# Sorted mixture-of-experts rows: scattering the blocks' results to token order, with 36 sorted tiles in place of 32

## What was changed

- 36 tiles are sorted and 20 dense: 14 dense tiles run ahead of the blocks and 6 behind them (`TAIL = 3` units of two tiles). The sorted rows need 156 blocks in place of 140.
- Ranking goes in six chunks of 6 tiles in place of four of 8.
- Each row takes along its own number in token order (67 numbers to a row in place of 66). VectorE copies the numbers of a block to integers (`yrow`), and GpSimd scatters a block's results with two indirect DMAs of 128 rows to token order while later blocks run; before, one direct DMA stored them. Rows of the sorted order that no token fills go to places of their own behind the tokens' rows.
- The sorted order is filled beforehand with blank rows copied from an input in device memory, which hold those places; before, with zeros from the on-chip buffer.
- The gathers behind the blocks become one direct DMA to a tile. One tile is turned back after every expert step of the last six dense tiles, in place of every third step.

```diff
@@ -41,18 +41,19 @@
 GS = 32
-ST = 32
+ST = 36
 DT = NT - ST
-CHUNK = 8
+CHUNK = 6
 NCH = ST // CHUNK
...
 NB = -(-((ST * TW * 2 + NPR * (BT - 1)) // BT) // 4) * 4
-ROWW = C + 2
+ROWW = C + 3
 SUBW = 2 * ROWW + 2 * E
+HW = NCH * NPR * CG // (4 * CH0 * 2)
 PWC = H0 + 2 * CH0 * C + 2 * CH0 + 1
-ZF = NB * BT * ROWW // P // NT
+XROWS = -(-NB * BT // (NT * P)) * NT * P
 CAPACITY = float(-(-T * PIX * 5 // (4 * E)))
@@ -84,8 +85,8 @@
     ROWS_OF = dram("scr_rows", [ST, GW, SUB * SUBW])
-    XS = dram("scr_sorted", [NB * BT, ROWW])
-    YS = dram("scr_sorted_out", [NB * BT, C])
+    XS = dram("scr_sorted", [XROWS, ROWW])
+    YT = dram("scr_rows_out", [ST * TW * 2 + XROWS, C])
     PID = dram("scr_pair_of_block", [GW, 2], I32)
@@ -272,7 +275,8 @@
                         if exists(n):
-                            sp.dma_start(XS.rearrange("(p q) c -> p (q c)", p=P)[:, bass.ds(n * ZF, ZF)], zero[:])\
+                            sp.dma_start(blank(XS)[bass.ds(n, 1)].rearrange("o p w -> (o p) w"),
+                                         blank(A["blank_rows"])[bass.ds(n, 1)].rearrange("o p w -> (o p) w"))\
                                 .then_inc(cleared, 16)
@@ -479,9 +480,10 @@
         pos = sbuf(moe0, "position", [GW, ST * SUB * 2], I32)
-        pw = sbuf(moe0, "pair_weights", [GW, ST * SUB * 2, 2])
-        hs = sbuf(moe0, "hidden", [P, 2 * CH0, 2, TW])
-        onehot = hs[0:GW].rearrange("p k a w -> p (k a w)").bitcast(BF16)\
+        pw = sbuf(moe0, "pair_weights", [GW, ST * SUB * 2, 3])
+        hidden_all = sbuf(moe0, "hidden", [P, 2 * CH0, 2, HW])
+        hs = hidden_all[:, :, :, 0:TW]
+        onehot = hidden_all[0:GW].rearrange("p k a w -> p (k a w)").bitcast(BF16)\
             .rearrange("p (c j g) -> p c j g", c=NCH, j=NPR)
@@ -735,6 +737,7 @@
         NU = DT // 2
+        TAIL = 3
         TOP2_STEPS = 17
@@ -823,6 +826,7 @@
             lane = sbuf(ctx, "lane", [GW, 2])
+            own = sbuf(ctx, "own_row", [GW, ST * SUB * 2])
             before = sbuf(ctx, "before", [GW, GW])
@@ -888,6 +892,7 @@
                                                   op0=ALU.add, op1=ALU.mult))
+                    link(dve.tensor_copy(pw[:, :, 2], own[:]))
                     link(dve.tensor_scalar(pw[:, :, 0], signed[:], 0.5, None, ALU.add))
@@ -942,7 +948,8 @@
             ys = sbuf(ctx, "block_out", [P, 2, BT])
-            share = sbuf(ctx, "block_shares", [P, 4, 2, 2])
+            share = sbuf(ctx, "block_shares", [P, 4, 2, 3])
+            yrow = sbuf(ctx, "block_rows_to", [P, 2, 2], I32)
             part = sbuf(ctx, "block_part", [P, 2, 2, C])
@@ -953,15 +960,16 @@
                 sem(ctx, "p4s_" + s) for s in ("pid", "sent", "fixed", "turned", "turned_added"))
-            turn, share_done, xs_done, b_up, b_gelu, b_down, ys_done, back, part_done, yo_done = (
-                sem(ctx, "p4s_" + s) for s in ("turn", "share", "xs", "up", "gelu", "down", "ys", "back", "part", "yo"))
+            turn, share_done, xs_done, b_up, b_gelu, b_down, ys_done, back, part_done, yo_done, yrow_done = (
+                sem(ctx, "p4s_" + s) for s in ("turn", "share", "xs", "up", "gelu", "down", "ys", "back", "part", "yo",
+                                               "yrow"))
             rows_in = [sem(ctx, f"p4s_rows{b}") for b in range(2)]
...
             got = [sem(ctx, f"p4s_got{b}") for b in range(4)]
-            D1 = NU // 2
-            ONE = SUB * SUBW
+            D1 = NU - TAIL
+            ST_ROWS = 2 * TW
             flat = move[:].rearrange("p b t w -> p (b t w)")
@@ -1002,8 +1010,8 @@
 
-                g, r = divmod(16 * (u - D1) + k - 3 - late, 3)
-                return g if r == 0 and 0 <= g < ST - 1 else None
+                g = 2 * E * (u - D1) + k - 3 - late
+                return g if 0 <= g < ST - 1 else None
 
@@ -1020,7 +1028,7 @@
                             at = ROWW * im + C
-                            pool.tensor_copy(rows_[:, :, at:at + 2],
+                            pool.tensor_copy(rows_[:, :, at:at + 3],
                                              pw[:, 16 * j:16 * j + 16, :].rearrange("p (q i) v -> p q i v", i=2)[:, :, im])\
@@ -1035,17 +1043,17 @@
                     for n in range(NB):
-                        pool.wait_ge(yo_done, 2 * n + 2)
-                        pool.dma_start(YS.rearrange("(n p s) c -> n p (s c)", p=P, s=2)[n],
-                                       yo[:, n % 2].rearrange("p s c -> p (s c)")).then_inc(y_out[n % 2], 16)
+                        pool.wait_ge(yrow_done, n + 1)
+                        for s in range(2):
+                            pool.wait_ge(yo_done, 2 * n + s + 1)
+                            pool.indirect_dma_start(YT, bass.IndirectOffsetOnAxis(yrow[:, n % 2, s:s + 1], 0),
+                                                    yo[:, n % 2, s], None).then_inc(y_out[n % 2], 16)
                     for b in range(2):
-                        pool.wait_ge(y_out[b], 16 * NB // 2)
+                        pool.wait_ge(y_out[b], 16 * NB)
                     for k in range(ST):
                         wait(pool, turned, k - 3)
-                        for g in range(SUB * 2):
-                            i = SUB * 2 * k + g
-                            pool.indirect_dma_start(gathered(k)[:, C * g:C * g + C], None, YS,
-                                                    bass.IndirectOffsetOnAxis(pos[:, i:i + 1], 0)).then_inc(got[k % 4], 16)
+                        pool.dma_start(gathered(k), YT[ST_ROWS * k:ST_ROWS * (k + 1)]
+                                       .rearrange("(p g) c -> p (g c)", p=GW)).then_inc(got[k % 4], 16)
 
@@ -1135,7 +1143,7 @@
 
-                        pe.wait_ge(got[g % 4], 16 * SUB * 2 * (g // 4 + 1))
+                        pe.wait_ge(got[g % 4], 16 * (g // 4 + 1))
                         wait(pe, turned_in, g)
@@ -1313,7 +1321,7 @@
                         wait(dve, yo_done, 2 * (n - 3))
-                        dve.tensor_copy(share[:, m % 4], tkb[:, m % 4, :, C:C + 2]).then_inc(share_done, 1)
+                        dve.tensor_copy(share[:, m % 4], tkb[:, m % 4, :, C:C + 3]).then_inc(share_done, 1)
                         for h in range(2):
@@ -1321,7 +1329,8 @@
                         dve.wait_ge(back, n + 1)
-                        wait(dve, y_out[m % 2], 8 * (n - m % 2))
+                        wait(dve, y_out[m % 2], 16 * (n - m % 2))
+                        dve.tensor_copy(yrow[:, m % 2], share[:, m % 4, :, 2]).then_inc(yrow_done, 1)
                         for s in range(2):
@@ -1925,6 +1934,10 @@
     a["pair_code"] = np.array([(E - x) * E + E - y for x, y in pairs], f)
+    blank = zeros(XROWS, ROWW)
+    blank[:, C + 2] = ST * TW * 2 + np.arange(XROWS)
+    a["blank_rows"] = blank
+    a["own_row"] = np.arange(ST * GW * SUB * 2, dtype=f).reshape(ST, GW, SUB * 2).transpose(1, 0, 2).reshape(GW, -1)
     a["lane"] = np.arange(2 * GW, dtype=f).reshape(GW, 2)
```

More of the change, by code:

```diff
@@ L258, in build @@
             ln = Norm(ctx, "ln1", 4, 2)
-            zero = sbuf(ctx, "zero", [P, ZF])
-            zero_set, cleared = sem(ctx, "p1_zero"), sem(ctx, "p1_cleared")
+            cleared = sem(ctx, "p1_cleared")
             consts, eps_set, x_in, added = (sem(ctx, "p1_" + s) for s in ("consts", "eps", "x", "added"))
@@ L265, in build, with blank @@
             with nc.Block() as block:
+                def blank(rows_):
+                    return rows_.rearrange("(n p q) c -> n p (q c)", n=NT, p=P)
                 @block.sync
@@ L296, in _ @@
                     load(1, UNIT - 1)
-                    sp.wait_ge(zero_set, 1)
                     every_tile(sp, step, UNIT, 0)
@@ L387, in _ @@
                 def _(pool):
-                    pool.memset(zero[:], 0.0).then_inc(zero_set, 1)
                     def step(n, m):
@@ L865, in _ @@
                     before_of = cps[0:GW, 0, 0:NCH * NPR].rearrange("p (c j) -> p c j", j=NPR)
-                    dve.wait_ge(rank_in, 32)
+                    dve.wait_ge(rank_in, 48)
                     dve.wait_ge(counted, 2)
@@ L897, in _ @@
                 def _(pe):
-                    pe.wait_ge(rank_in, 32)
+                    pe.wait_ge(rank_in, 48)
                     pe.wait_ge(v_done, marks["rows"])
@@ L922, in _ @@
                     sp.dma_start(lane[:], A["lane"]).then_inc(rank_in, 16)
+                    sp.dma_start(own[:], A["own_row"]).then_inc(rank_in, 16)
                     sp.dma_start(ident[:], A["ident"]).then_inc(consts, 16)
```

## The program it belongs to

```python
gate_logits = xf @ Wg + bg                      # 8 experts
top_w, top_i = jax.lax.top_k(gate_logits, 2)
top_w = jax.nn.softmax(top_w, axis=-1)
w_dense = jnp.sum(jax.nn.one_hot(top_i, E) * top_w[..., None], axis=1)
out = jnp.zeros_like(xf)
for e in range(E):                              # W1: 64 -> 256, W2: 256 -> 64
    h = jax.nn.gelu(xf @ W1[e] + b1[e], approximate=False)
    out = out + w_dense[:, e:e + 1] * (h @ W2[e] + b2[e])
```

## The kernel as it stood

| | us |
|---|---|
| median of three runs | 2624.27 (2615.57 to 2625.70) |
| span of the profiled execution | 2626.6 |
| TensorE busy | 2201.5 (84%) |
| VectorE busy | 1431.0 (54%) |
| ScalarE busy | 1371.9 (52%) |
| GpSimd busy | 955.8 (36%) |

### Its profile

How to read it: one execution, slowest core, us unless ns; L and a number is a source line. 1 busy time by engine, 2 the same in 40 slices (tenths; PEclk the granted TensorE clock), 3 DMA queues, 4 the chain that set the end, 5 groups by cost and what they waited for, 6 DMA issues and landing times. The chain is left out here.

```text
span 2626.6 us, 39227 instructions
## 1 busy us (share of the span) xinstructions
PE 2201.5 (84%) x11016; PEld 1073.4 (41%) x11016; DVE 1431.0 (54%) x3115; ACT 1371.9 (52%) x2501; POOL 955.8 (36%) x994
## 2 busy tenths in 40 slices
PE   8868466674999951999999899997999992988987
PEld 3432234341333310555555333333887870322222
DVE  6852578876444420566666344443778872344445
ACT  6630333332555520677777455553666661666665
POOL 3320322213766564111111777772666650000000
PEclk9978778667999975999999999997999995999998
DMA  6667433334544423455544245430001111122221
GB/s 197 200 159 165 108 86 83 92 94 99 137 109 116 117 71 88 129 140 139 140 139 128 56 94 111 88 86 13 36 36 39 38 39 44 43 78 68 64 80 61
DMA packets 174831, 249.99 MB, mean 95 GB/s; under 512 B 56035, under 2 KB 145604, under 8 KB 171524
## 3 DMA queue, kind: packets, MB, share of 16 engines
q1 hardware_dynamic: 151812, 216.08, 31.2%
q0 software_dynamic: 22912, 32.61, 4.7%
HBM read 164.34 MB, written 84.24 MB: 95 GB/s over the span
## 5 line engine op out<-in xcount | busy, mean ns | idle before, releaser
L1244 ACT ACTIVATE hidden<-hidden_psum,b 128x896 f32<-128x896 f32 x384 | 365.9, 1003 | 303.2 <-PE hidden_psum L1116 300.2
L1116 PE MATMUL hidden_psum<-tokens,w 64*128 64x448 f32 x1536 | 344.1, 567 | 29.9 <-PEq L844 29.2
L1298 DVE SCALAR_TENSOR_TENSOR weighted<-y_psum,b,w_bc 128x448 f32<-128x448 f32 x192 | 131.3, 684 | 387.3 <-PE y_psum L1131 387.3
L170 PE MATMUL ln_xc<-X,centre 128*128 128x448 f32 (+1 forms) x448 | 240.9, 623 | 113.9 <-DVE X L699 94.8
L1131 PE MATMUL y_psum<-hidden,w 128*64 128x448 f32 x1536 | 331.0, 552 | 0.0
L210 ACT ACTIVATE ln_r<-ln_var,eps 128x448 f32<-128x448 f32 x280 | 177.4, 634 | 283.9 <-PE ln_var L199 156.6
L1257 ACT ACTIVATE hidden<-hidden_psum,block_weights 128x256 f32<-128x256 f32 x560 | 219.7, 474 | 177.9 <-PE hidden_psum L1180 177.9
L1047 POOL DMA_INDIRECT moved_rows<-scr_sorted_out,position x256 | 252.1, 985 | 79.8 <-issue 77.1
L1029 POOL DMA_INDIRECT scr_sorted<-moved_rows,position x256 | 251.0, 981 | 77.9 <-issue 73.5
L221 DVE SCALAR_TENSOR_TENSOR ln_q<-ln_var,ln_rr 128x448 f32<-128x448 f32 x280 | 173.4, 619 | 125.1 <-ACT ln_rr L216 123.1
L1116 PEld LDWEIGHTS hidden_psum<-tokens,w 64*128 64x128 f32 x1536 | 133.3, 187 | 213.0 <-issue 107.8
(11 more groups left out here) (187 smaller groups left out, 3249.3 us busy)
## 6 DMA issues: line engine op xcount, KB each, us to landing
w_bc<-scr_wtok SPq DMA_DIRECT2D x48, 896.0 KB
block_weights<-in_pair_w SPq DMA_DIRECT2D x140, 258.5 KB, 2.8
scr_xn<-xn SPq DMA_DIRECT2D x80, 224.0 KB, 1.9
tokens_plus_y<-scr_xn SPq DMA_DIRECT2D x56, 224.0 KB, 2.6
out<-out_tile SPq DMA_DIRECT2D x56, 224.0 KB, 1.9
X<-in_x SPq DMA_DIRECT2D x6, 1792.0 KB, 8.0
scr_sorted<-zero SPq DMA_DIRECT2D x56, 165.0 KB, 3.3
block_rows<-scr_sorted SPq DMA_DIRECT2D x140, 66.0 KB, 2.4
```

What stands on the lines that cost most here:

```text
L170: pe.matmul(self.xc[:, b, 0:TW], CEN[:], x, start=True, stop=True).then_inc(self.centred, 1)
L1116: mm = pe.matmul(hp[:, s % 2, a, 0:TW], w1[rows_of, s * P:(s + 1) * P], S[rows_of, b, :], start=True, stop=True)
L1244: act.activation(hs[:, k % (2 * CH0)], hp[:, k % 2, :, 0:TW], ACT.Gelu, bias=b1[:, e, c:c + 1])\
```

## A guess before measuring

Bounds in turn: GpSimd's scatters before the blocks, TensorE in the blocks, TensorE in the dense tiles behind. Terms +15 +51 +46 -161 +2 +72 sum to 25 us slower: 2650 us, between 2595 and 2730.

## Timing with the edit

The edit cost 2.1% of the run time.

The changed kernel took 2677.39 us (median; 2667.32 to 2681.54), against 2624.16 us before: 1.0208 of before, with a 95% interval of 1.0182 to 1.0234. The forecast was slower, by 25 us; it became slower by 53 us.

A forecast was written before the change was run, and what follows sets the result against it.

The forecast's parts named there:

- The wait for the bank: Behind the blocks: TensorE stands some 2.0 us at each of 36 turn backs until VectorE frees the one PSUM bank; 72 us.
- The dense tiles behind the blocks (the tail): Six of twelve dense tiles remain: 48 expert steps fewer give 161 us; four more turn backs cost 2, waits 72.
- a fall of the granted clock: In the tail interrupted by turn backs: the granted clock may fall, making the time more than forecast; no size given.
- The first block: Before the blocks: two more scatter groups at 25.5 us each put the blocks 51 us later; moved dense tiles only fill the wait.
- 16 more blocks: In the blocks: they go from 140 to 156 at 2.86 us a block, 46 us more.
- scattering two results is slower than a block: In the blocks: if two result scatters per block take longer than a block, the time is more; no size given.
- Ranking in six chunks and copied blank rows: Before the first dense tile: six rank chunks instead of four and blank rows copied from memory may cost an estimated 15 us.
- The strongest way to the other side: Behind the blocks: VectorE's adds are done in time, TensorE does not stand at turn backs, 72 us fall away; about 2575 us.

## Review

### Why the direction was right and the size too small

The change moved 12 dense tiles to 6 behind the blocks and paid for it with two more scatter groups and 16 more blocks. It became slower, 1.0208 of before (1.0182 to 1.0234), because the six dense tiles that remain took 282 us, where 184.5 us was enough for them once a wait of TensorE was taken away. The main cause is the order of the adds. A tile is now turned back at every expert step instead of every third, into one bank of PSUM (the memory that TensorE writes to); VectorE frees the bank one step later, behind that step's weighing and adding, so TensorE waits 2.1 us in 34 of 36 turn backs, 71.7 us in all. The waits then cost a second time: 15 expert steps ran eight matmuls in 3.36 us in place of 1.77, some 24 us, at half the granted clock. With the add moved into the turn back's own step and nothing else altered, both vanish, those six tiles take 184.5 us, and the kernel takes 2581.94 us, 0.9833 of before (0.9799 to 0.9866).

Point by point:

- *The wait for the bank, forecast at 36 times 2.0 us, or 72 us:* right, 71.7 us measured, and again 71.7 us in a second profile.
- *The dense tiles behind the blocks (the tail), forecast at 87 us less, 161 for 48 steps fewer against 2 and 72 for the turn backs: mis-sized; they shrank by 71.9 us.* This is the step that failed, and the largest error of the sum. The forecast named a fall of the granted clock as a risk and put it into the sum at nothing; it was 15 steps of 1.6 us, some 24 us. In part it was made up by what went from the tail of before: 7.4 us of waits for gathered rows and a step at half clock of its own, some 9 us.
- *The first block, forecast 51 us later through two more scatter groups:* 54.3 us between the first dense tile and the first block. The two dense tiles put ahead only filled the wait, as forecast; TensorE stood 79.6 us after 79.4 before.
- *16 more blocks, forecast at 46 us:* 52.9 us. This is the second term that was too small. The forecast named the risk, that scattering two results is slower than a block, and gave it no price either. A block's pace is unchanged where nothing waits, but VectorE now waits 25.2 us in 25 waits for the scattered results to land, where it waited 1.7 us once, and TensorE 7.7 us for VectorE, where it waited 1.9. With 32 sorted tiles and the same 140 blocks as before, the stretch took 424.5 us with the wait at the turn backs and 428.0 without, in place of 414.7, so the new way of the results costs the blocks 10 to 13 us by itself, VectorE's copy of the row numbers included.
- *Ranking in six chunks and copied blank rows, forecast at 15 us without a working:* 9.0 us in the first profile and 14.2 in the second. The two kernels with 32 sorted tiles copied the blank rows too and reached the first dense tile at 628.3 and 623.7 us, where it was 626.2 before, so the cost lies with 36 tiles in six chunks and not with the copy.
- *The strongest way to the other side, no wait at the turn backs and about 2575 us:* it did not come about. The run without the wait came to 2581.94 us, near that time, but the price of 72 us was too low: 102 us came back (2683.78 us, the changed kernel in the same comparison, less 2581.94), as the clock's loss went with the wait. That the time fits is in part luck: by its profile the blocks took 58.5 us more than before, forecast at 46, and the tail 169 us less, forecast at 159.

The stretches of the two first profiles differ by 39 us, 14 more than forecast: 15 from the tail, 7 from the blocks and 3 from the first block, less 6 from the ranking and 5.5 from the later stages. The medians differ by 53 us, another 14 more. Of these, 10 come from the choice of execution: the profiled one of the changed kernel was the fastest of its four, 2667.32 us against the median of 2677.39. A second profile of it had a span 48 us over that of before, and half of its further 9 us lay ahead of the first dense tile. In which stretches the executions that were not profiled lose more stays open.

That the sorted part is larger is not what makes the kernel slower. With the wait in place, the new kernel with 32 sorted tiles took 2711.56 us, 1.0336 of before (1.0318 to 1.0354); without the wait, 2628.26 us, 1.0015 (0.9996 to 1.0035). So 36 tiles were worth some 28 us with the wait (2711.56 less the 2683.78 us of the changed kernel in that comparison) and 46 us without it (2628.26 less 2581.94), while the new way of the results alone brought nothing: its gathers had lain beside dense tiles, and what it takes from the tail it puts into the blocks.

The Trainium skill, in its page "TensorE: Matmul & The Clock Gate", section "A second HAM failure mode: psum-queue depth-cycling", tells of a matmul kernel that cycles through PSUM, in which short idle times between groups of matmuls make the clock swing between its two levels. The trace agrees in kind: 1.77 us at a granted clock of 1.00 (2.4 GHz) and 3.31 us at 0.51 (1.2 GHz) for the same eight matmuls, after waits of 2.1 to 2.5 us for a PSUM bank.

### What to carry to other kernels

When the interval between two uses of a single buffer is shortened, count the steps between its last use and the instruction that frees it: a release that came one step late cost next to nothing here with a turn back at every third step (0.6 us of waits in all), and 2.1 us each time with one at every step. Look where the release stands in the freeing engine's own order before adding a buffer; here it only had to come one step earlier. A second bank was not tried. And price such short, regular waits on TensorE twice, once as the wait and once as the clock that they may cost: here 72 and 24 us.

### What the runs showed of the hardware that was not expected

- The granted clock fell to its lower level in 15 of the tail's steps although TensorE never stood longer than 2.5 us at a time there. It had been waiting 2.1 us in each step of 6.07 us, and most of the falls came at every second step, 13.6 us apart. With these waits gone and nothing else altered, the granted clock was 1.00 over the 170 us read.
- A group of 16 scatters takes 23 to 29 us beside the dense tiles and 22.4 us where TensorE stands still (1028.58 to 1050.96 us in the changed kernel): what differs is mostly GpSimd's wait before the next group's load, 1.5 us in the quiet stretch and up to 7.6 us beside the tiles, which the profile puts down mostly to the landing of scatters. The 16 scatters themselves take 19.5 to 21.0 us in either place, so GpSimd's issue sets most of a group's time.
